# Four place tables, four norms in the prologue, and stack rows written as fp32 words

### Which function is being tuned?

```python
def _adaln(x, emb, w, b):
    gb = emb[:, 0, :] @ w.T + b
    g, be = jnp.split(gb, 2, axis=-1)
    return _ln(x) * (1.0 + g[:, None, :]) + be[:, None, :]
for i in range(NL):                       # NL = 6
    xn = _adaln(x, noise_emb, n1_w[i], n1_b[i])
    q, k, v = split(xn @ qkv_w[i].T)      # rope on q and k, 16 heads
    x = x + _attn(q, k, v, src_mask) @ so_w[i].T
    xn = _adaln(x, noise_emb, n2_w[i], n2_b[i])
    q = rope(xn @ cq_w[i].T); k = rope(context @ ck_w[i].T); v = context @ cv_w[i].T
    x = x + _attn(q, k, v, ctx_mask) @ co_w[i].T
    xn = _adaln(x, noise_emb, n3_w[i], n3_b[i])
    x = x + (gelu(xn @ f1_w[i].T + f1_b[i]) @ f2_w[i].T + f2_b[i])
# then x + experts(layernorm(x)): top 2 of 8 experts, 640 rows each, 256 -> 512 -> 256
```

### What does the change do?

- Two place tables become four: short and long slots, each in a form for the slot after a long one. Places of chunks and of the steps of the norms move; in short slots that are followed by one without its own early norm, the statistics of the next job are taken late in the slot before (`LN_NEXT`).
- VectorE takes both maxima of a unit ahead of the side chunk if the unit's first place holds HQ, HK, O, F1 or F2.
- The prologue computes the modulation of four norms; the other fourteen come as side chunks G (product) and GT (transposes) in slots 0 and 1, from weights loaded into buffers that are free there.
- The constant rows of both pairs of stacks are set in the prologue as fp32 words that hold two bf16 values each. Before, one pair was set at the start of the layers and the other after the first splits.
- In the head of the layers VectorE does the split of the first job, which GpSimd did; GpSimd sets the ones of v.
- x comes in four DMAs instead of one.
- In the experts the transposes run two parts ahead instead of one.

```diff
-SHORT_PLACES = {
-    "HV": [1, 3], "T1": [2, 4, 5, 7], "HT": [6, 8], "HQ": [9, 10], "HK": [12, 14],
-    "T2": [15, 17], "O": [19, 21],
+NORM_WEIGHTS = {0: {1: (18, 20), 2: (22, 24), 4: (26, 28)}, 1: {3: (25, 27)}}
+SHORT = {
+    "M": [23, 0], "HV": [1, 3], "T1": [2, 4, 6, 8], "HT": [5, 7], "HQ": [9, 11], "HK": [13, 15],
+    "T2": [16, 18], "O": [19, 21], "SPLIT": (13, 15, 19, 21),
+    "LN_NEXT": dict(stats=[22, 22, 23, 23], aggregate=24, guess=25, newton=26, tiles=[27, 27, 28, 28]),
 }
-LONG_PLACES = {
-    "HV": [1, 3], "T1": [2, 4, 5, 7], "HT": [6, 8], "T2": [9, 10], "O": [11, 12], "HQ": [13, 14],
-    "HK": [15, 16], "LT": [17, 18], "F1": [19, 20, 21, 22, 23, 24, 25, 26], "F2": [27, 28, 30, 31],
+SHORT_AFTER_LONG = {
+    "M": [24, 0], "HV": [1, 3], "T1": [2, 4, 6, 8], "HT": [7, 9], "HQ": [10, 12], "HK": [14, 16],
+    "T2": [17, 18], "O": [20, 21], "SPLIT": (14, 16, 20, 22),
+    "LN_HT": dict(stats=[0, 0, 0, 0], aggregate=1, guess=2, newton=3, tiles=[3, 4, 4, 5]),
+    "LN_NEXT": dict(stats=[22, 22, 23, 23], aggregate=24, guess=25, newton=26, tiles=[27, 27, 28, 28]),
 }
-SHORT_SHIFT, LONG_SHIFT = (23, 0), (29, 0)
-NORM_PLACES = {
-    "HT": dict(stats=[0, 0, 1, 1], aggregate=1, newton=3, tiles=[3, 3, 4, 4]),
-    "LT": dict(stats=[12, 12, 12, 12], aggregate=13, newton=15, tiles=[15, 15, 16, 16]),
+LONG = {
+    "M": [29, 0], "HV": [1, 3], "T1": [2, 4, 5, 6], "T2": [7, 8], "O": [9, 10], "HT": [11, 12], "HQ": [13, 14],
+    "HK": [15, 17], "LT": [16, 18], "F1": [19, 20, 21, 22, 23, 24, 25, 26], "F2": [27, 28, 30, 31],
+    "SPLIT": (16, 18, 20, 22), "GELU": (23, 27),
+    "LN_LT": dict(stats=[10, 10, 10, 10], aggregate=11, guess=12, newton=13, tiles=[13, 14, 14, 15]),
 }
-GUESS_PLACES = {"HT": 2, "LT": 14}
-SHORT_SPLIT = (13, 15, 18, 20)
-LONG_SPLIT = (16, 18, 20, 22)
-GELU_PLACES = (23, 27)
+LONG_AFTER_LONG = {**LONG, "LN_HT": dict(stats=[0, 0, 0, 0], aggregate=1, guess=2, newton=3, tiles=[3, 4, 4, 5])}
 SLOT_UNITS = 16
 MASKED = -3.0e38
...
+            pool.wait_ge(s_const, 5)
+            pairs_of = lambda ap: ap.rearrange("p h n -> p (h n)").bitcast(F32)
+            for i in range(2):
+                for e in range(2):
+                    heads = slice(8 * e, 8 * e + 8)
+                    first, second = first_rows(e) + 32, second_rows(e) + 32
+                    pool.memset(pairs_of(qs[i][first:first + 32, heads, :]), TWO_ONES).then_inc(s_rows, 1)
+                    pool.memset(pairs_of(qs[i][second:second + 32, heads, :]), 0.0).then_inc(s_rows, 1)
+                    pool.memset(pairs_of(ks[i][first:first + 32, heads, :]), 0.0).then_inc(s_rows, 1)
+                    pool.memset(pairs_of(ks[i][second:second + 32, heads, :]), TWO_ONES).then_inc(s_rows, 1)
+            pool.wait_ge(s_rows, 16)
...
             act.preload_act_table_set(EXP_SET)
-            for g in range(NG):
-                act.wait_ge(s_gb, g + 1)
-                nc.scalar.activation(gb[:, g, :], ps[:, g, :], ACT.Copy).then_inc(s_gbc, 1)
             act.wait_ge(s_const, 5)
             act.wait_ge(s_rs, 1)
             nc.scalar.activation(lnv[:, :], mv[:, :, 1], ACT.Ln, bias=eps[:, 0:1]).then_inc(s_rs, 1)
             act.wait_ge(s_rs, 2)
             nc.scalar.activation(y0[:, :], lnv[:, :], ACT.Exp, scale=-0.5).then_inc(s_rs, 1)
+            act.wait_ge(s_gb, 1)
+            nc.scalar.activation(gb[:, :], ps[:, 0, :], ACT.Copy).then_inc(s_gbc, 1)
...
+def modulation(nc, mod, nb, bank, g, m):
+    w = min(4, 3 * NL - 4 * g)
+    src = bank[:, m * P:m * P + 32 * w].rearrange("p (j c) -> p j c", j=w)[:, :, 0:B]
+    return nc.vector.scalar_tensor_tensor(mod[:, 4 * g:4 * g + w, m, :], src, 1.0 if m < 2 else 0.0,
+                                          nb[:, 4 * g:4 * g + w, m:m + 1].to_broadcast([P, w, B]), ALU.add, ALU.add)
...
+        def places_of(k):
+            after_long = k < 2 or is_ffn(k - 1) or k == 2
+            return ((SHORT, SHORT_AFTER_LONG), (LONG, LONG_AFTER_LONG))[is_ffn(k)][after_long]
+        def norm_steps(k):
+            steps, places = [], places_of(k)
+            if "LN_HT" in places and k + 1 < 2 * NJ:
+                steps.append((k, "HT", places["LN_HT"]))
+            if "LN_LT" in places:
+                steps.append((k, "LT", places["LN_LT"]))
+            if "LN_NEXT" in places and "LN_HT" not in places_of(k + 1) and k + 2 < 2 * NJ:
+                steps.append((k + 1, "HT", places["LN_NEXT"]))
+            return steps
...
+                for g in NORM_WEIGHTS.get(k, {}):
+                    if k:
+                        sp.wait_ge(s_full, start[k])
+                    load_norm_weights(g)
...
+                elif what == "G":
+                    pe.wait_ge(s_nw[c], 16 * len(norm_weights[c]))
+                    bank = begin(k, what, c)
+                    for kk in range(KD):
+                        for i in range(4):
+                            weights = norm_weights[c][min(i, len(norm_weights[c]) - 1)]
+                            mm = nc.tensor.matmul(bank[32 * i:32 * i + 32, :], condT[:, kk, :], weights[:, kk, :],
+                                                  start=(kk == 0), stop=(kk == KD - 1))
+                    mm.then_inc(s_full, 1)
+                elif what == "GT":
+                    wait_read(pe, place, k, "G", c)
+                    transposes(begin(k, what, c), [gb[:, m * P:(m + 1) * P] for m in range(4)])
...
-                for what, c in slot_chunks(-1)[0]:
-                    side_work(-1, what, c)
-                for b in range(2):
-                    nc.vector.memset(v[b][:, :, :], 1.0).then_inc(s_vones, 1)
+                for w, name in enumerate(("HQ", "HK")):
+                    for c in range(2):
+                        side_work(-1, name, c)
+                    wait_read(dve, place, -1, name, 1)
+                    if w:
+                        dve.wait_ge(s_low, 1)
+                    nc.vector.tensor_tensor(rot[:, 0, :], ropep[:, 0, :], ropep[:, 1, :], ALU.subtract).then_inc(s_rot, 1)
+                    nc.vector.tensor_tensor(rot[:, 1, :], ropep[:, 2, :], ropep[:, 3, :], ALU.add).then_inc(s_rot, 1)
+                    dve.wait_ge(s_hi, w + 1)
+                    nc.vector.tensor_tensor(rot[:, :, :], rot[:, :, :], parts[w][:, 0, :, :], ALU.subtract).then_inc(s_r1, 1)
+                    dve.wait_ge(s_mid, w + 1)
+                    if w:
+                        dve.wait_ge(s_bounce[0], PART_DMAS)
+                    nc.vector.tensor_tensor(low[:, :, :], rot[:, :, :], parts[w][:, 1, :, :], ALU.subtract).then_inc(s_low, 1)
...
                 plan = slot_chunks(k)
-                ffn = is_ffn(k)
                 for at in range(2 * SLOT_UNITS):
                     u, half = divmod(at, 2)
-                    if p1:
+                    both = any(what in ("HQ", "HK", "O", "F1", "F2") for what, c in plan[2 * u])
+                    if p1 and half == 0:
                         maximum(k, at)
-                        if at == 17:
-                            shift_parts(k, 0)
+                        if both:
+                            maximum(k, at + 1)
+                    if p1 and half == 1 and not both:
+                        maximum(k, at)
+                    if p1 and at == 16:
+                        shift_parts(k, 0)
...
             gather_T(0)
             hidden(0)
+            gather_T(1)
             for n in range(len(PARTS)):
                 if n + 1 < len(PARTS):
-                    gather_T(n + 1)
                     hidden(n + 1)
+                if n + 2 < len(PARTS):
+                    gather_T(n + 2)
                 outputs(n)
...
+            read_T(0)
+            read_T(1)
             gates(0)
-            read_T(0)
             for n in range(len(PARTS)):
-                if n + 1 < len(PARTS):
-                    if n % 2 == 1:
-                        gates((n + 1) // 2)
-                    read_T(n + 1)
+                if n + 2 < len(PARTS):
+                    read_T(n + 2)
+                    if n % 2 == 0:
+                        gates(n // 2 + 1)
                 biased(n)
```

More of the change, by code:

```diff
@@ L83 @@
 DVE_PER_LAYER = 196
+TWO_ONES = 1.0 + 0x3F80 / 2 ** 23
 EXP_SET = "natural_log_exp_and_others"
@@ L151, in build, with prepare @@
         s_pad = top.enter_context(nc.semaphore("empty_rows_set"))
-        prepare(nc, a, x, mod, ident, identb, eps, maskrow)
-        layers(nc, a, x, mod, ident, identb, eps, maskrow, rows, acc, s_pad)
+        with ExitStack() as attention:
+            stack = lambda name: attention.enter_context(nc.sbuf_tensor(name, [P, H, S], BF16))
+            qs = [stack(f"qstack{i}") for i in range(2)]
+            ks = [stack(f"kstack{i}") for i in range(2)]
+            condT = attention.enter_context(nc.sbuf_tensor("condT", [P, KD, 32], F32))
+            nb = attention.enter_context(nc.sbuf_tensor("nb", [P, 3 * NL, 4], F32))
+            prepare(nc, a, x, mod, ident, identb, eps, maskrow, qs, ks, condT, nb)
```

(131 more changed lines are left out.)

### What does the profiler show before the change?

The page is one execution under the profiler, slowest core; times in us unless marked ns, Lnnn a source line. Parts: engine busy times, 40 slices in busy tenths (PEclk is TensorE's granted clock), DMA queues, the critical chain, the costliest instruction groups (busy, mean ns, idle before and its releaser), DMA issues. The chain is left out here.

```text
span 4440.6 us, 68492 instructions
## 1 busy us (share of the span) xinstructions
PE 3940.5 (89%) x20630; PEld 1833.7 (41%) x20630; DVE 2907.1 (65%) x4711; ACT 2561.9 (58%) x4302; POOL 857.7 (19%) x518
## 2 busy tenths in 40 slices
PE   3699999999999999999999999999999999997467
PEld 1233344533344533345433345433345433354355
DVE  3777766677766678766678766678766677752311
ACT  1376656667666567666567665567666566654122
POOL 4312121112121112211111211111211121200133
PEclk7799999999999999999999999999999999999689
DMA  5354323244323244332244332244332344410234
GB/s 162 85 135 108 97 69 78 63 108 120 87 78 72 60 113 119 87 80 65 67 108 116 94 72 66 68 108 116 97 75 59 74 129 111 109 30 13 83 99 95
DMA packets 271578, 396.39 MB, mean 89 GB/s; under 512 B 28312, under 2 KB 218400, under 8 KB 270880
## 3 DMA queue, kind: packets, MB, share of 16 engines
q1 hardware_dynamic: 263904, 382.18, 34.1%
q0 software_dynamic: 7296, 9.51, 1.3%
HBM read 226.63 MB, written 170.67 MB: 89 GB/s over the span
## 5 line engine op out<-in xcount | busy, mean ns | idle before, releaser
L837 ACT ACTIVATE prob<-ps 128x512 f32<-128x512 f32 x3072 | 1768.2, 596 | 1225.2 <-PE ps L761 1207.6
L999 DVE TENSOR_REDUCE negmax<-ps 128x2 f32<-128x1024 f32 x1536 | 1836.7, 1219 | 217.6 <-PE ps L788 195.2
L761 PE MATMUL ps<-qstack,kstack 114*128 114x512 bf16 x3072 | 1162.4, 389 | 100.1 <-ACT prob L837 84.8
L774 PE MATMUL psv<-prob,v 128*32 128x512 f32 x6144 | 829.5, 612 | 0.0
L761 PEld LDWEIGHTS ps<-qstack,kstack 114*128 114x128 bf16 x3072 | 284.6, 97 | 1190.3 <-ACT prob L837 794.5
L616 POOL TENSOR_TENSOR rot<-ropep 128x512 f32<-128x512 f32 x96 | 122.5, 1276 | 2486.7 <-DVE ropep L1032 2467.7
L788 PE MATMUL ps<-kstack,qstack 49*128 49x512 bf16 x3072 | 496.8, 388 | 97.9 <-DVE negmax L999 76.8
L736 PE MATMUL side<-anat,wf 128*128 128x256 f32 x1536 | 377.1, 388 | 9.9 <-DVE hT L1037 8.9
L1037 DVE TENSOR_SCALAR hT<-side,f1b 128x256 f32<-128x256 f32 x384 | 168.2, 479 | 303.6 <-PE side L736 303.6
L747 PE MATMUL side<-wf,hT 128*128 128x256 f32 x1536 | 347.9, 379 | 2.8 <-DVE x L1044 1.6
L736 PEld LDWEIGHTS side<-anat,wf 128*128 128x128 f32 x1536 | 285.6, 192 | 65.7 <-DVE hT L1037 30.9
(11 more groups left out here) (158 smaller groups left out, 3722.1 us busy)
## 6 DMA issues: line engine op xcount, KB each, us to landing
bounce<-parts SPq DMA_DIRECT2D x480, 256.0 KB, 2.5
qstack<-bounce SPq DMA_DIRECT2D x384, 192.0 KB, 5.5
kstack<-bounce SPq DMA_DIRECT2D x384, 192.0 KB, 6.1
bounce<-low SPq DMA_DIRECT2D x96, 256.0 KB, 2.1
ctxT<-in_ctxT SPq DMA_DIRECT2D x24, 512.0 KB, 3.9
nw<-in_nwT SPq DMA_DIRECT2D x18, 512.0 KB, 11.3
w<-in_w SPq DMA_DIRECT2D x16, 512.0 KB, 4.8
wself<-in_wself SPq DMA_DIRECT2D x24, 256.0 KB, 4.0
```

Source lines behind the costliest of these rows:

```text
L761: nc.tensor.matmul(ps2[:, n % RING2, :], kk[0:ROWS, h, kt * P:(kt + 1) * P], q[0:ROWS, h, :], start=True, stop=True).then_inc(s_p2full, 1)
L774: mm = nc.tensor.matmul(psv[32 * i:32 * i + 32, 0, :], v[j % 2][:, kt, (HD + 1) * h:(HD + 1) * h + 32], prob[:, 4 * (u % 2) + i, :], start ...
L837: nc.scalar.activation(prob[:, 4 * (u % 2) + i, :], ps2[:, n % RING2, :], ACT.Exp, scale=HD ** -0.5).then_inc(s_prob, 1)
L999: nc.vector.tensor_reduce(out_at, ps1[:, 2 * (n % 2):2 * (n % 2) + 2, :], AX, ALU.max, negate=True).then_inc(s_p1free, 1)
```

### How long did it take before?

| what | value |
|---|---|
| median of three runs | 4456.39 us |
| profiled execution, its own time | 4442.28 us |
| its span in the profile | 4440.6 us |
| TensorE busy | 3940.5 us (89%) |
| VectorE busy | 2907.1 us (65%) |
| ScalarE busy | 2561.9 us (58%) |
| GpSimd busy | 857.7 us (19%) |
| TensorE busy in 1040 to 1680 us (one layer) | 597.92 of 640 us |
| first pass 1 matmul of the layers | at 107.81 us |
| prologue; from its end to that matmul | 0 to 47.8 us; 47.8 to 107.8 us |

### What was expected?

TensorE was taken to set the time in the layers (busy 598 of 640 us), and chains in which it idles at both ends. Gains of 22 + 30 + 17 = 69 us gave 4387 from 4456 us, range 4335 to 4432 us.

### Faster or slower?

The edit hardly moved the run time (-0.43%).

The changed kernel takes 4436.5 us (median of six runs, 4424.56 to 4442.84 us) against 4456.72 us for the kernel before; the ratio is 0.9957, with a 95% interval of 0.9943 to 0.997. The forecast was 4387 us with a range of 4335 to 4432 us. The traces are of one execution each (4442.28 us before, 4424.56 us changed), so sums from them can differ by some us from differences of medians.

A forecast was written before the change was run, and what follows sets the result against it.

The forecast's parts named there:

- the start: Prologue, head and slots 0 and 1, called the early part in the forecast: 22 us gained.
- the layers: Six layers: 5 of 26 us of TensorE's waits per layer taken as gained, 30 us in all.
- the experts: Experts: TensorE idles 20.8 us for gT copies; transposes one part further ahead hide them behind outputs, about 17 us gained.
- 24 us up to the first matmul of the row maxima: Prologue and head: prologue ends near 35 instead of 47.8 us, then 13.28 us shrink to about 2; together 24 us.
- a net loss of 2 us in the first two slots: Slots 0 and 1: collision gone, but three groups of side work in slot 0, one in slot 1; net about -2.
- one VectorE tile waits for one memset: Prologue: memsets run beside the normalisation, one tile per memset; as fp32 words each memset takes about 1.75 us.
- The collision in slot 0: Slot 0: 6.14 us for two VectorE tiles, which the change was to remove.
- three of TensorE's waits: Each layer: 10.3 us for normed tiles, 8.9 for maxima, 6.8 for rope products; 5 of these 26 us gained.
- The way in which it could have been slower: Paired maxima delay side bank reads; TensorE waits 2 us more in 48 slots, 96 us lost, 4513 us; slower chance 0.06.
- the side bank: The one bank whose reads the paired maxima would delay, costing TensorE some 2 us in each of 48 slots.

### Why was the prediction right in direction and wrong in size?

The forecast was 4387 us as the sum of three gains: 22 us at the start, 30 us in the layers, 17 us in the experts. Measured was 4436.5 us, outside the range. The direction is in part luck: the start and the experts gained 60 us by the traces, where 39 were forecast, and the layers lost 42 of them. (A slot is the stretch of one attention job; each layer has eight, four short ones and then four long ones with the feed-forward work. Slots 2 to 47 are called the layers here, and what is ahead of them the start.)

**The start: right, and better than its sum.** The forecast took 24 us up to the first matmul of the row maxima and a net loss of 2 us in the first two slots. That matmul came 26.8 us earlier (80.96 against 107.81 us). That one VectorE tile waits for one memset held as well: sixteen tiles took 19.61 us beside memsets of 1.8 us. Slots 0 and 1 were mis-sized: slot 0 went from 69.99 to 60.56 us and slot 1 from 64.87 to 65.36, and 35.8 us in all were gained. The collision in slot 0 was read too small: the forecast counted 6.14 us for two tiles of the norm, but the other two had taken 4.14 us, and TensorE had waited 5.38 and 6.59 us for the maxima behind them; its longest wait for a maximum in slot 0 is now 1.60 us. What the modulation chunks cost there was not measured apart; for its net loss of 2 us the forecast had no working that fits, since four groups of side work at its 4 us each against 6.14 us would be a loss of 10. The Trainium skill (SBUF — State Buffer, "SBUF: two separate sides") says that VectorE and GpSimd share a port pair as an exclusive lock for a whole instruction, where the VectorE operation runs in a 2-port mode, or has two SBUF inputs and the GpSimd operation reads SBUF. The trace agrees with such a lock: the tile of 0.35 us (1.38 us for four when alone) takes 1.2 us beside the memsets (19.61 / 16). No run here shows the mode in which the tile ran.

**The experts: right, the size low.** Forecast 17 us; the end of the program became 23.8 us shorter, and TensorE's idle time before the experts' first product fell from 20.8 to 1.3 us, and the busy time of that product from 77.1 to 73.6 us. The forecast gave no reason why it took 17 and not all of the 20.8 us.

**The layers: the wrong step.** The forecast read three of TensorE's waits, for normed tiles, for maxima and for rope products, 26 us a layer, and took 5 of them as gained, 30 us in all. The layers became 41.8 us longer. The wait for maxima did not shrink, it grew from 47.8 to 81.7 us over the layers, that for rope products from 38.3 to 52.6 us, and a wait of 36.0 us for the shift rows, which the layers had not had, was added; the wait for normed tiles alone shrank, from 54.8 to 31.2 us.

A gain in the layers exists: with two faults of the new places undone, the kernel took 4301.9 us, and its layers were 77 us shorter than before (3672.8 against 3750.1 us). But most of it is not where the forecast looked. The three waits together were then 24 us shorter than before, all of it for normed tiles (maxima 46.8, rope products 39.0 us). A further 32 us came out of TensorE's wait for ScalarE's Exp, from 77.7 to 45.5 us, which was the longest of its waits before and which the forecast left out, and 22 us out of TensorE's busy time (3516.9 to 3495.1 us), as it spent 31 instead of 68 us at half clock. So even without the faults two of the three waits that were forecast to shrink did not.

The two faults took 119 us of the layers (3791.9 against 3672.8 us):

- *The shift parts stand between two maxima.* VectorE computes the first half's shift parts at place 16 instead of 17, ahead of the second maximum of that unit. TensorE can issue the next scores only when that maximum is done. In the short slots GpSimd works on the rope of the keys in the same microseconds, and operations of 0.18 and 0.19 us take 1.17 and 1.20 us. GpSimd had held them in the kernel before too (1.06, 0.19 and 1.14 us), but there they stood behind both maxima, and TensorE did not wait. In the changed kernel it idles 2.0 to 2.1 us in the second, third and fourth short slot of every layer, 18 times in all, and after 10 of these waits its granted clock was at half for 3.4 us; in the first short slot it waits 2.4 us for rope products that VectorE reads late for the same reason. With the shift parts put behind the maximum, and nothing else changed, the kernel took 4367.0 us: this fault cost 69.5 us (61.6 us of it in the layers, by the traces of one execution each), and it is the main cause of the miss. In the long slots the same order costs nothing: there the three operations take 0.17, 0.19 and 0.18 us, as GpSimd is idle at that time.
- *The split of the keys comes one to two places later.* In slot 10, the first short slot of a layer, ScalarE takes the high part 54.3 us after the slot's start, 4 us after GpSimd has made its input (50.1 us). Behind it in SyncE's queue stand the write of the low part, ten stack loads, and last the shift rows of the job whose scores come next. TensorE waited 43.7 us for these rows in 22 slots of the whole program, where it had waited 4.0 us in one, and it began the second short slot of a layer at half clock. With the split at its old places the kernel took 4384.5 us, and with the split left late but the shift rows issued ahead of the loads 4373.2 us. Both removed the wait in the layers, which became 42.6 and 40.2 us shorter by the traces; the fault cost 52 us by the first time.

**The way in which it could have been slower.** The forecast gave it as the paired maxima delaying the reads of the side bank, 2 us in each of 48 slots. The price is near that of the short slots, but the mechanism is another: with the paired maxima kept and the two faults undone, the layers were the shortest of all kernels measured. The order of the maxima was not measured apart from the new places.

**What the places were worth as made.** With all old places and the old order, and the new start and experts, the kernel took 4390.5 us. That is 65 us under the kernel before (4455.8 us in the same runs; 57 us by the traces), where the forecast had 39 us for these two parts. The new places then took 46 of them back.

In short, the sum came from the waits of the kernel before. The terms for the start and the experts were right in sign and too small; in the layers new waits were looked for in one place only, the side bank. The two that came lay in the order of operations on VectorE and in the order of SyncE's queue, and both can be read from the diff: `at == 17` became `at == 16`, and the last pair of SPLIT moved from 18, 20 to 19, 21 and to 20, 22 in the two short tables.

### What carries over to other kernels?

When a schedule table moves, follow each moved item to whatever stands behind it in the same in-order queue: here a split that came 4 us later pushed back transfers that it had nothing to do with, and issuing those first repaired it as well as moving the split back. Keep short dependent steps on VectorE behind the operation that TensorE waits for, above all where GpSimd works in the same microseconds: a step of 0.2 us can take 1.2. In layers whose TensorE is 93% busy, a wait of 2 us repeated in every slot can cost more than its length: here the granted clock was at half for 3.4 us after 10 of 18 such waits. List all of TensorE's waits before forecasting what a new schedule gains: here the longest, for Exp, was left out, and with the faults undone it gave 32 us where the three that were counted gave 24.

### What did the runs show of the hardware?

- VectorE's small operations were held by GpSimd's tensor operations until these ended: 0.18 us became 1.17 us, and 2.13 us beside a GpSimd operation of 2.13 us. The maxima, which read PSUM, kept their 1.22 us beside the same operations.
- A memset on GpSimd took half the time with half the elements: the same bytes took 3.50 us as 32 x 4096 bf16 and 1.80 us as 32 x 2048 fp32 words.
- In the layers of the kernel before, of the changed one and of the one with both faults undone, TensorE's granted clock fell to half (1.2 GHz) for 3.4 or 6.8 us at a time, each time during an idle time of TensorE of 1.6 to 4.9 us or within 3 us behind one. Not every such idle time was followed by it: of 18 waits of 2.0 to 2.1 us, 10 were. From slot 2 to the end of the layers the changed kernel spent 113 us at half clock, the kernel before 68, and the kernel with both faults undone 31.
